# Statistics of five heads on ScalarE for three tiles, and a middle group combined head by head

### What does this kernel compute?

```python
def reference(x, src, dst, ...):
...
    def _L3_gnn_ref(x, edge_index, Ws, Wb, a_w, a_b):
...
        v_src, v_tgt = (edge_index[0], edge_index[1])
        n = x.shape[0]
        outs = []
        for h in range(Ws.shape[0]):
            Wx = x @ Ws[h] + Wb[h]
            d = Wx.shape[-1]
            s = Wx[v_tgt] @ a_w[h, :d] + Wx[v_src] @ a_w[h, d:] + a_b[h]
            s = jax.nn.leaky_relu(s, negative_slope=0.2)
            alpha = _segment_softmax(s, v_tgt, n)
            outs.append(jax.ops.segment_sum(alpha[:, None] * Wx[v_src], v_tgt, num_segments=n))
        return jnp.stack(outs, axis=1).reshape(n, -1)
    edge_index = jnp.stack([src, dst])
    x = _layernorm(x + _L0_gnn_ref(...), axis=-1)
    x = _layernorm(x + _L1_gnn_ref(...), axis=-1)
    x = _layernorm(x + _L2_gnn_ref(...), axis=-1)
    x = _layernorm(x + _L3_gnn_ref(...), axis=-1)
    return x
```

### What does the change do?

ScalarE makes the statistics of columns 0 to 319 for tiles 5, 6 and 7 in two passes each: a copy scaled by 1/320 whose accumulated sum is the mean, and a square with the mean taken off, whose accumulated sum is the sum of squared deviations. The passes are placed between its scaled sums; VectorE makes these statistics for tiles 0 to 4 only. In the middle group (tiles 3 to 5) VectorE combines head 6 and head 7 one after the other, with one multiply-and-add per tile and head in place of a product and a sum over the group. ScalarE's square roots of group 0 now stand ahead of the scaled sums of head 7 of group 1, and it normalises tile 2 before the scaled sums of group 2. A semaphore is renamed, and VectorE fills a column of counts with one memset.

```diff
--- before.py
+++ after.py
@@ -97,6 +97,7 @@
 LAST = H - 1
 PAIR_BANK = (1, 3, 5)
 STAT_COLS = (0, (LAST - 2) * DH, D)
+STAT_ACT = 5
 W3_BANK = (4, 5, 0, 1, 4, 5, 4, 5)
 UV_BANK = (2, 3, 6, 7, 2, 3, 2, 3)
 NORM_ACT, NORM_DVE = (0, 1, 2, 3, 4, 5, 6), (7,)
@@ -259,6 +260,7 @@
         ln16 = sb("ln16", [P, 1], F32)
         nv = sb("nv", [P, NT, H], F32)
         st8 = early[:, 0:12 * NT].rearrange("p (t s) -> p t s", t=NT)
+        nmean = sb("nmean", [P, NT - STAT_ACT], F32)
         mv8 = sb("mv8", [P, NT, 2], F32)
         mcol = uvt[:, 0].rearrange("p (t h) -> p t h", t=NT)
         wm = sb("wm", [P, 2, KT], F32)
...
@@ -735,16 +737,31 @@
                     for t in range(*LAST_BANKS[b]):
                         scaled_sum(LAST - 1 + i, t)
 
-                for b in range(2):
-                    scaled_sums(b, 0)
-                    scaled_sums(b, 1)
+                seen = uf[:].rearrange("p q n -> p (q n)")
+                cells = STAT_COLS[1]
+                act.wait_ge(S["x_added"], LAST - 2)
+                for n, t in enumerate(range(STAT_ACT, NT)):
+                    act.activation(seen[:, n * cells:(n + 1) * cells], xcur[:, t, 0:cells], ACT.Copy, scale=1.0 / cells,
+                                   accum_out=st8[:, t, 4:5]).then_inc(S["accum_in"], 1)
+                act.wait_ge(S["accum_in"], KT + NT - STAT_ACT)
+                copy(nmean[:], st8[:, STAT_ACT:NT, 4], -1.0).then_inc(S["accum_in"], 1)
+                scaled_sums(0, 0)
+                act.wait_ge(S["accum_in"], KT + NT - STAT_ACT + 1)
+                for n, t in enumerate(range(STAT_ACT, NT)):
+                    n += NT - STAT_ACT
+                    act.activation(seen[:, n * cells:(n + 1) * cells], xcur[:, t, 0:cells], ACT.Square,
+                                   bias=nmean[:, t - STAT_ACT:t - STAT_ACT + 1],
+                                   accum_out=st8[:, t, 5:6]).then_inc(S["accum_in"], 1)
+                scaled_sums(0, 1)
+                scaled_sums(1, 0)
                 deviations(0)
+                scaled_sums(1, 1)
                 last_norm(0)
                 last_norm(1)
+                last_norm(2)
                 scaled_sums(2, 0)
                 scaled_sums(2, 1)
                 deviations(1)
-                last_norm(2)
                 last_norm(3)
                 last_norm(4)
                 last_norm(5)
@@ -1706,6 +1723,29 @@
                     part = comb[:, q, 0:NT, 0:DH]
                     tt(part, part, rdf[:, q, 0:NT].unsqueeze(2).broadcast_to([P, NT, DH]), ALU.mult).then_inc(S["att_in"], 1)
 
+                def head_sums(b, i):
+                    t0, t1 = LAST_BANKS[b]
+                    n = t1 - t0
+                    h = LAST - 1 + i
+                    o = ps[:, PAIR_BANK[b] + i, 0:n * YW].rearrange("p (t d) -> p t d", t=n)
+                    c = pair[:, i, t0:t1, :]
+                    dve.wait_ge(S["head_done"], LAST + 2 * b + i)
+                    dve.wait_ge(S["scaled"], NT + 2 * t0 + (i + 1) * n)
+                    link(tt(c, c, o[:, :, DH + 1:YW], ALU.subtract))
+                    if i == 0:
+                        last_scales(b - 1)
+                    link(tt(c, c, dense[:, t0:t1, h, :], ALU.add))
+                    link(dve.reciprocal(rdf[:, i, t0:t1], c[:, :, DH]))
+                    for t in range(t0, t1):
+                        xs = xcur[:, t, h * DH:(h + 1) * DH]
+                        stt(xs, pair[:, i, t, 0:DH], rdf[:, i, t:t + 1], xs, ALU.mult, ALU.add).then_inc(S["x_last"], 1)
+
+                def head_stats(b):
+                    t0, t1 = LAST_BANKS[b]
+                    for t in range(t0, t1):
+                        dve.wait_ge(S["x_last"], t1 + t - 2 * t0 + 1)
+                        dve.bn_stats(st8[:, t, 6:12], xcur[:, t, STAT_COLS[1]:D])
+
                 def last_sums(b):
                     t0, t1 = LAST_BANKS[b]
                     n = t1 - t0
@@ -1730,7 +1770,9 @@
                     t0, t1 = LAST_BANKS[b]
                     dve.drain()
                     for t in range(t0, t1):
-                        dve.bn_aggr(mv8[:, t, :], st8[:, t, :]).then_inc(S["mv8_in"], 1)
+                        if t >= STAT_ACT:
+                            dve.wait_ge(S["accum_in"], KT + NT - STAT_ACT + 1 + t - STAT_ACT + 1)
+                        dve.bn_aggr(mv8[:, t, :], st8[:, t, 3 if t >= STAT_ACT else 0:]).then_inc(S["mv8_in"], 1)
 
                 def last_scales(b):
                     t0, t1 = LAST_BANKS[b]
@@ -1742,6 +1784,7 @@
                     ts(xcur[:, t, :], xcur[:, t, :], rstd[:, t:t + 1], nmr[:, t:t + 1], ALU.mult, ALU.add).then_inc(S["out_dve"], 1)
 
                 link(ts(nv[:], vb[:], -1.0 / BIG, None, ALU.mult))
+                link(dve.memset(st8[:, STAT_ACT:NT, 3:4], float(STAT_COLS[1])))
                 dve.wait_ge(S["y_lo"], NT + 2)
                 dve.wait_ge(S["uvc_done"], NT)
                 dve.wait_ge(S["q_in"], 1)
@@ -1759,11 +1802,13 @@
                 combine_scaled(LAST - 2)
                 combine_close(LAST - 2)
                 dve.wait_ge(S["x_added"], LAST - 2)
-                for t in range(NT):
+                for t in range(STAT_ACT):
                     dve.bn_stats(st8[:, t, 0:6], xcur[:, t, 0:STAT_COLS[1]])
                 last_sums(0)
                 last_moments(0)
-                last_sums(1)
+                head_sums(1, 0)
+                head_sums(1, 1)
+                head_stats(1)
                 last_moments(1)
                 last_sums(2)
                 last_moments(2)
```

More of the change, by code:

```diff
@@ L594, in _ @@
                         if c >= 2:
-                            act.wait_ge(S["norm_in"], c - 1)
+                            act.wait_ge(S["accum_in"], c - 1)
                         act.activation(junk[:, c % 2 * D:c % 2 * D + D], w3t[:, c, :], ACT.Square,
-                                       accum_out=wm[:, 0, c:c + 1]).then_inc(S["norm_in"], 1)
+                                       accum_out=wm[:, 0, c:c + 1]).then_inc(S["accum_in"], 1)
                 for n in (2 * k - 1, 2 * k):
@@ L1572, in _ @@
             link(tt(wm[:, 1], wbc[:], wbc[:], ALU.mult))
-            dve.wait_ge(S["norm_in"], KT)
+            dve.wait_ge(S["accum_in"], KT)
             link(stt(wm[:, 0], wm[:, 0], float(D), wm[:, 1], ALU.mult, ALU.add))
```

### What does the profiler show before the change?

The page is one execution under the profiler, slowest core; times in us unless marked ns, Lnnn a source line. Parts: engine busy times, 40 slices in busy tenths (PEclk is TensorE's granted clock), DMA queues, the critical chain, the costliest instruction groups (busy, mean ns, idle before and its releaser), DMA issues.

```text
span 381.7 us, 7740 instructions
## 1 busy us (share of the span) xinstructions
PE 368.6 (97%) x2740; PEld 217.1 (57%) x2740; DVE 276.7 (72%) x604; ACT 235.9 (62%) x404; POOL 99.0 (26%) x89
## 2 busy tenths in 40 slices
PE   8799999999999999999999999999999999999990
PEld 3355585444444444444444444444558889999990
DVE  7799989469986772216755445554895979999995
ACT  8999867678522445222751111468876999999445
POOL 3003000099700468000990000367300000112200
PEclk9999999999999999999999999999999999999997
DMA  5970060032000000000442000033203112210006
GB/s 164 385 239 0 3 201 21 2 125 95 2 0 0 1 2 3 0 2 0 83 93 46 0 0 2 18 79 79 46 2 116 57 55 94 76 58 3 2 5 222
DMA packets 27975, 22.70 MB, mean 59 GB/s; under 512 B 19553, under 2 KB 20769, under 8 KB 27937
## 3 DMA queue, kind: packets, MB, share of 16 engines
q1 hardware_dynamic: 27072, 19.06, 16.7%
q10 hardware_dynamic: 864, 3.15, 2.3%
HBM read 15.87 MB, written 2.13 MB: 47 GB/s over the span
## 4 chain that ended last, share of the span: by engine, by line
PE 92%; ACT 3%; DVE 3%; issue 1%; DVEq 0%; POOL 0%; POOLq 0%
PE ps L801 22%; PE ps L1207 14%; PE ps L1147 8%; PE ps L1048 7%; PE ps L1089 7%; PE ps L1011 7%; PE ps L1002 7%; PE ps L848 6%; PE ps L992 4%; PE ps L977 4%; PE ps L869 3%; ACT cts L513 2%; PE ps L924 1%; PE ps L889 1%; ACT cts L521 1%
## 5 line engine op out<-in xcount | busy, mean ns | idle before, releaser
L801 PE MATMUL ps<-big,xTs 128*128 128x512 f16 x384 | 84.3, 379 | 0.0
L801 PEld LDWEIGHTS ps<-big,xTs 128*128 128x128 f16 (+1 forms) x384 | 37.0, 98 | 43.4
L711 ACT ACTIVATE big<-big,uvt 128x1024 bf16<-128x1024 f32 x55 | 58.8, 1149 | 0.0
L611 ACT ACTIVATE big<-xcur,nmr,rstd (+1 forms) x24 | 19.5, 814 | 33.5 <-DVE nmr L1504 33.5
L447 POOL TENSOR_TENSOR big<-xcur,big x16 | 18.5, 1157 | 60.1 <-ACT xcur L612 59.2
L848 PE MATMUL ps<-big,xTs 128*128 128x512 f32 x64 | 32.6, 606 | 0.0
L481 ACT ACTIVATE big<-ps 128x512 f16<-128x512 f32 (+1 forms) x16 | 9.4, 587 | 33.3 <-PE ps L801 30.9
L1147 PE MATMUL ps<-big,cst 128*128 128x260 f16 x256 | 29.8, 275 | 0.0
L464 POOL TENSOR_TENSOR xcur<-xcur,c 128x512 f32<-128x512 f32 x6 | 7.5, 1250 | 83.4 <-DVE c L1707 83.4
L1048 PE MATMUL ps<-cst,big 128*128 128x512 f16 x128 | 27.8, 379 | 0.1
L1011 PE MATMUL ps<-big,adj 128*128 128x512 f16 x128 | 27.9, 379 | 0.0
(11 more groups left out here) (228 smaller groups left out, 713.3 us busy)
## 6 DMA issues: line engine op xcount, KB each, us to landing
big<-u_rows ACTq DMA_DIRECT2D x6, 512.0 KB, 3.6
xcur<-in_x SPq DMA_DIRECT2D x1, 2048.0 KB, 17.1
out<-xcur SPq DMA_DIRECT2D x8, 256.0 KB, 2.2
big<-in_W SPq DMA_DIRECT2D x1, 1024.0 KB, 6.1
xTs<-in_xT SPq DMA_DIRECT2D x1, 1024.0 KB, 10.2
big<-in_W3T SPq DMA_DIRECT2D x1, 1024.0 KB, 13.0
xTs<-in_W1T SPq DMA_DIRECT2D x1, 1024.0 KB, 5.4
xTs<-in_wc SPq DMA_DIRECT2D x1, 1024.0 KB, 8.2
```

Of the source, the lines that this page charges most:

```text
L711: act.activation(above[:, a % AHEAD, :], uf[:, h % 2], ACT.Relu, scale=BIG, bias=vb[:, j, h:h + 1]).then_inc(S["above_in"], 1)
L801: return mm(bank, lhs(k)[a], rhs(k)[b], start=start and k == 0 and n == 0, stop=stop and k == KT - 1 and n == 2)
```

### How long did it take before?

| | before |
|---|---|
| time, median of 3 runs | 383.8 us (383.74 to 384.11) |
| profiled execution, its own time | 383.57 us |
| its span | 381.7 us |
| TensorE matmul busy | 368.6 us (97%) |
| VectorE busy | 276.7 us (72%) |
| ScalarE busy | 235.9 us (62%) |
| GpSimd busy | 99.0 us (26%) |
| granted TensorE clock, mean | 0.993 |

### Did it help?

New time over old: 0.9981, so close to no change.

The changed kernel takes 383.07 us (median of 16 runs, 382.59 to 383.32), the kernel before beside it 383.75 us (16 runs, 383.59 to 384.11). The ratio is 0.9981, 95% interval 0.9973 to 0.9988: 0.68 us faster, with the interval from 0.46 to 1.04 us (383.75 times 0.0012 and 0.0027).

A forecast was written before the change was run, and what follows sets the result against it. TensorE was taken to set the time up to the last matmul, then VectorE's lateness in the tail, worth 0.77 us until TensorE and the scaled sums limit: 383.8 - 0.7 = 383.1 us, range 382.7 to 383.8.

The forecast's parts named there:

- Where the loss was: Tail: the last group's scaled sums ready at 372.82 us, VectorE subtracting only at 373.59; 0.77 us is all to win.
- What limits now: Tail after the change: TensorE and the last scaled sums limit, with VectorE free near 372.4, ahead of 372.82 us.
- ScalarE can carry the work: ScalarE before group 0: takes three statistics at 0.45 to 0.5 us per pass, so group 0 starts at about 364.3.
- the strongest way to a slower kernel: ScalarE passes cost more (table load or long accumulator reads), middle group ends behind 373.6: about 384.7 us; slower chance 0.08.
- Both halves are needed: Middle group: group 0's moments end some 0.9 us earlier, so head 6 is combined before head 7's sums come.
- The step that was off in size: VectorE, middle group: head 7 alone needs about 0.35 + 0.35 + 0.2 + 0.5 us, statistics and moments 1.3 more.
- The sum: Whole kernel: nearly the whole 0.77 us comes through, 383.8 - 0.7 = 383.1 us; chances faster 0.40, within 0.2% 0.52.

### Why was the prediction right?

The main cause: VectorE came late to the last group of tiles (6 and 7), since it was still busy with the middle group (3 to 5), while the scaled sums of the last group, which ScalarE makes from TensorE's results, stood ready. The change ends that lateness: the statistics moved to ScalarE let VectorE reach the middle group earlier, and the head-by-head form lets it work on head 6 there instead of waiting for head 7. From the start of TensorE's last part (head 7 of tiles 6 and 7) the last group's first VectorE operation came 3.33 us later before and 2.64 us later after, and the median fell by 0.68 us, from 383.75 to 383.07 us.

| kernel | last group starts | last normalisation starts | ratio to before |
|---|---|---|---|
| before | 3.33 | 7.46 | 1 |
| changed | 2.64 | 6.70 | 0.9981 |
| statistics on ScalarE alone | 3.36 | 7.43 | 0.9993 |
| head-by-head form alone | 3.60 | 7.74 | 1.0001 |
| changed, less VectorE work | 2.64 | 6.70 | 0.9976 |
| before, less VectorE work | 2.65 | 6.73 | 0.9981 |

The two middle columns are us after TensorE starts head 7 of tiles 6 and 7, from one profile each. "Less VectorE work" leaves out VectorE's statistics of columns 320 to 511 for tiles 3 to 5. Each ratio is uncertain by 0.0009 or less, 0.35 us; the two kernels with one half of the change each also have ScalarE's new order of work.

- **Where the loss was.** The prediction said that the scaled sums of the last group were ready 0.77 us before VectorE took them up, and that this was all there was to win. It held: 0.69 us of it came through. With 0.88 us of VectorE's statistics of the middle group left out of the old kernel, and nothing else changed, the last group began 0.68 us earlier and the ratio was 0.9981 (0.9972 to 0.9990), that of the change.
- **What limits now.** It said TensorE and the scaled sums behind it. It held as far as the cap goes: with the same 0.88 us left out of the changed kernel VectorE waited 0.89 us for those sums and the last group began no earlier, at 2.64 us. But in the changed kernel VectorE's own work on the middle group ends at 373.26, the sums at 373.23, so the two limit it together.
- **ScalarE can carry the work.** The prediction gave ScalarE three statistics of columns 0 to 319 and estimated 0.45 to 0.5 us for each of the six passes. The copies are issued every 0.46 us (359.84, 360.30), the squares every 0.55 us (362.09, 362.64, 363.18), the latter a little above it. Group 0 (tiles 0 to 2) then started at 364.55. The forecast 364.3 was on the clock of the old trace, and TensorE's last part comes 0.43 us later in this trace, which makes it 364.7. The prediction had ScalarE end last there; its scaled sums ended at 363.73 + 0.72 = 364.45, and VectorE's own five statistics at 362.52 + 2.06 = 364.58, so VectorE set the start. The last table load stands at 291 us, far ahead of the tail, so the strongest way to a slower kernel did not come about. A third normalisation ahead of the last scaled sums cost nothing either: ScalarE still waited 0.39 us for TensorE between them. With the statistics moved and the middle group combined as before, that normalisation came late and the scaled sums ended 3.25 us after TensorE and not 2.54, so it is free only together with the new form.
- **Both halves are needed.** The prediction's sum used the time freed by the statistics for head 6 of the middle group, combined ahead of head 7. With the statistics moved and the middle group combined as before VectorE waited 1.44 us for head 7's sums and gained nothing (ratio 0.9993, 0.9984 to 1.0002). With the new form alone it had 0.69 us more work in the group and only 0.42 us of head start, and the last group began 0.27 us later.
- **The step that was off in size.** It said that head 6 would be combined before head 7's sums came, and VectorE free 0.4 us ahead of the last scaled sums (372.4 against 372.82). Head 7's sums were ready at 369.08 + 0.73 = 369.81, and VectorE took them up only at 370.38, 0.57 us late. Its work on the middle group ended at 373.26, against 373.23 for the last scaled sums: the forecast spare time was not there. Head 6 took 2.0 us (368.38 to 370.38) and head 7 up to its statistics 1.59 us (370.38 to 371.97), where 1.4 us was forecast for a head. The three multiply-adds of a head took 0.68 us instead of 0.5, and head 6 has group 0's reciprocal and shift inside it, which the prediction's sum left out: 0.18 and 0.16 us of work and 0.21 us of waiting for the square root. Even at the forecast price head 6 would have ended at 368.2 + 1.4 = 369.6, behind the 369.48 at which head 7's sums were taken up before. Since the two just met, the miss cost under 0.1 us. By these rows one more operation on VectorE in the group would have cost time; no run tested it.
- **The sum.** 383.8 - 0.7 = 383.1 us was forecast, 383.07 measured. Part of this closeness is luck, as the time of one and the same kernel differs by more: the old one had a median of 383.75 us in one set of runs and of 384.06 in another.

### What carries over to other kernels?

Before moving work off an engine, find the next wait of that engine: time freed ahead of a wait for another engine turns into waiting (1.44 us here), unless the work behind the wait is split so that a part of it can go first. And read the cap from the trace before building: the distance between an operand's being ready and its being taken (0.77 us) bounded every variant: in none did the last group start more than 0.69 us earlier. Leaving a little work out of the old kernel finds the same bound in one run.

### What did the runs show of the hardware?

**Accumulating passes on ScalarE.** In the changed kernel the copies of line 744 and the squares of line 752 are, as shortest, median and longest ns, with the first and last start in us:

```profile
L744 ACT ACTIVATE big<-xcur x3: 512/516/521, 359.8 to 360.8; 128x320 f32<-128x320 f32 x3
L744 ACT ACTIVATION_READ_ACCUMULATOR big<-xcur x3: 242/247/252, 360.2 to 361.1; 128x1 f32 x3
...
L752 ACT ACTIVATE big<-xcur,nmean x3: 557/560/566, 362.1 to 363.2; 128x320 f32<-128x320 f32 x3
L752 ACT ACTIVATION_READ_ACCUMULATOR big<-xcur,nmean x3: 197/199/205, 362.5 to 363.6; 128x1 f32 x3
```

The two rows of a copy add up to 0.76 us, yet the next one starts 0.46 us after the first: they overstate what the pass costs the engine by over a half. Those of a square, whose bias is a column in memory, add up to 0.76 us as well, and squares start 0.55 us apart. The Trainium skill, page "ScalarE: Activation LUTs", section "What ACT_TABLE_LOAD costs", gives an ACTIVATE with such a bias about 280 ns and 0.833 ns per column; an estimate by it is 547 ns for 320 columns, and the trace's 560 ns agrees.

**A gap in TensorE's stream that is as large as the effect.** The chain that ended last, at 143 us in the kernel before and then in the changed one, in order of time (start, duration, what):

```profile
142.95 0.13 issue
143.08 1.45 PE ps L1048 x6
```

```profile
142.97 0.53 issue
143.50 1.02 PE ps L1065 x4
```

Both come to the same point of the program at the same time, and TensorE, waiting for nothing that the profile shows, goes on 0.42 us later in the second. It keeps that delay to the end (370.26 and 370.69). In the six profiles the gap is 0.13, 0.19, 0.31, 0.31, 0.53 and 0.53 us, and TensorE's last part starts 227.2 us after TensorE goes on in each of them. TensorE's last part starts at 370.67 to 370.75 in the three kernels with the statistics on ScalarE and at 370.26 to 370.47 in the three others, with one profile of each. The run times speak against a lasting cost of the longer program. With the statistics moved and the middle group combined as before, TensorE's last part starts 0.41 us later than in the kernel before and what follows takes as long (7.43 and 7.46 us to the last normalisation): in every run this would make a ratio of about 1.0010, and it was 0.9993 (0.9984 to 1.0002). The profiled execution of the kernel before, with 383.57 us, was also shorter than any of the 16 runs beside the changed kernel (383.59 to 384.11). So chance from one execution to the next is more likely; what makes the gap stays open. The Trainium skill, page "Runtime: NRT & Kernel Launch", section "Instruction fetch mechanics", says that a taken branch out of the blocks of instructions at hand has to wait for a fetch; that would show as such a gap, and no run here tests it. In all six profiles the one packet of the instruction queue between 141 and 145 us moves 0.45 to 1.0 us after TensorE has gone on, and none moves within the gap.
